# A recurrent scan's decays loaded once to 16 partitions and spread within the chip, with two result buffers in place of three

### What does this kernel compute?

```python
def step(S, inp):
    k, v, q, beta = inp
    kn = k / (jnp.linalg.norm(k, axis=-1, keepdims=True) + 1e-06)
    retrieved = jnp.einsum('bhij,bhj->bhi', S, kn)
    delta = v - retrieved
    S = jnp.tanh(beta[..., None] * S + delta[..., None] * kn[..., None, :])
    Sq = jnp.einsum('bhij,bhj->bhi', S, q)
    out = Sq * jax.nn.silu(Sq)
    return (S, out)
```

### What was edited?

The decays of a step are fetched once, 16 rows of 8 KB, into one of two seed buffers on 16 partitions; a second transfer copies them from there, each row to eight partitions, into the same 1 MB buffer as before. The seed of step t+1 is issued after the copy of step t, once the copy of step t-1 has landed. The decays of steps 0 and 1 are loaded as before, in the first stage. The result ring has two tiles in place of three.

```diff
+SEEDS = 2
+def load_seed(sp, beta_rows, seed, t, seed_in):
+
+    s = t % SEEDS
+    sp.dma_start(seed[:, s], beta_rows[t // STEPS, :, :, t % STEPS].rearrange("n c f -> (n c) f")).then_inc(seed_in[s], 16)
+
+
+def spread_beta(sp, seed, beta, t, s, beta_in):
+
+    rows = seed[:, t % SEEDS].rearrange("q (a f) -> q a f", a=1).broadcast_to([B4 * COPIES, NCELL // COPIES, B8 * E])
+    sp.dma_start(beta[s][:], rows).then_inc(beta_in[s], 16)
...
-    KEEP = 3
+    KEEP = 2
...
+        seed = m.sb("beta_seed", [B4 * COPIES, SEEDS, B8 * E])
+        seed_in = [m.sem(f"seed_in{s}") for s in range(SEEDS)]
...
                     for a in range(2):
                         sp.wait_ge(t_ready[a], t + 1 - AHEAD)
-                load_beta(sp, beta_rows, beta, t, t % AHEAD, beta_in)
-
+                sp.wait_ge(seed_in[t % SEEDS], 16 * (t // SEEDS))
+                spread_beta(sp, seed, beta, t, t % AHEAD, beta_in)
+                if t + 1 < T:
+                    if t > SEEDS:
+                        sp.wait_ge(beta_in[(t - 1) % AHEAD], 16 * ((t - 1) // AHEAD + 1))
+                    load_seed(sp, beta_rows, seed, t + 1, seed_in)
+
+            load_seed(sp, beta_rows, seed, 2, seed_in)
             for t in range(2, AHEAD):
                 ahead(t)
```

### What did one profiled run look like?

The page is one execution under the profiler, slowest core; times in us unless marked ns, Lnnn a source line. Parts: engine busy times, 40 slices in busy tenths (PEclk is TensorE's granted clock), DMA queues, the critical chain, the costliest instruction groups (busy, mean ns, idle before and its releaser), DMA issues. The chain is left out here.

```text
span 859.0 us, 13403 instructions
## 1 busy us (share of the span) xinstructions
PE 645.4 (75%) x4580; PEld 412.5 (48%) x4581; DVE 361.1 (42%) x743; ACT 289.7 (34%) x603; POOL 356.4 (41%) x338
## 2 busy tenths in 40 slices
PE   4988668668787884597788885602999999999930
PEld 4655323223333332465577764501667666666620
DVE  2677745455565563624566753530111111111113
ACT  1433525445555555600344442200222222222200
POOL 3576658778889990025665610053000000000035
PEclk9999969999999996789699997555999999999975
DMA  8364379999999954100000002992010101010014
GB/s 293 101 169 134 102 184 222 218 208 211 213 211 214 221 125 133 50 0 14 3 2 0 0 0 79 417 403 74 19 37 24 37 24 37 24 37 24 25 61 134
DMA packets 52547, 96.27 MB, mean 112 GB/s; under 512 B 17400, under 2 KB 40984, under 8 KB 47512
## 3 DMA queue, kind: packets, MB, share of 16 engines
q1 hardware_dynamic: 50584, 90.46, 39.0%
q0 software_dynamic: 1920, 5.25, 1.9%
HBM read 76.15 MB, written 18.22 MB: 110 GB/s over the span
## 5 line engine op out<-in xcount | busy, mean ns | idle before, releaser
L556 POOL TENSOR_TENSOR new_state<-beta,state 128x1024 f32<-128x1024 f32 x76 | 178.6, 2364 | 36.2 <-DMA beta<-beta_rows 25.0
L602 DVE TENSOR_TENSOR new_state<-new_state,ps 128x1024 f32<-128x1024 f32 x76 | 92.8, 1221 | 89.3 <-POOL new_state L556 47.3
L563 ACT ACTIVATE state<-new_state 128x1024 f32<-128x1024 f32 x76 | 80.3, 1057 | 104.2 <-DVE new_state L602 104.2
L1517 POOL DMA_INDIRECT y_rows<-y_slots,slot_hi x10 | 10.0, 1003 | 240.7 <-PEq L58 237.9
L1475 DVE TENSOR_TENSOR hidden<-ps,gate 128x352 f32<-128x352 f32 x52 | 27.3, 525 | 166.2 <-ACT gate L1459 166.2
L634 PE MATMUL ps<-delta,keys_turned 32*128 32x256 f32 x608 | 56.3, 437 | 35.8 <-DVE delta L597 35.3
L1419 PE MATMUL ps<-expert_wd,hiddenT 128*128 (+1 forms) x312 | 76.8, 388 | 1.0 <-ACT hiddenT L1452 1.0
L1406 PE MATMUL ps<-expert_wg,xT_tile 128*128 x208 | 72.0, 470 | 0.6 <-ACT xT_tile L1443 0.6
L1406 PE MATMUL ps<-expert_wu,xT_tile 128*128 x208 | 71.3, 466 | 0.0
L1419 PEld LDWEIGHTS ps<-expert_wd,hiddenT 128*128 128x128 f32 (+1 forms) x312 | 55.2, 190 | 15.4 <-issue 9.9
L634 PEld LDWEIGHTS ps<-delta,keys_turned 32*128 32x128 f32 x608 | 26.8, 189 | 71.7 <-issue 71.7
(11 more groups left out here) (203 smaller groups left out, 1086.6 us busy)
## 6 DMA issues: line engine op xcount, KB each, us to landing
beta<-beta_rows SPq DMA_DIRECT2D x38, 1024.0 KB, 16.0
expert_wd<-in_wd SPq DMA_DIRECT2D x1, 6144.0 KB, 33.8
expert_wg<-in_wg SPq DMA_DIRECT2D x8, 704.0 KB
expert_wu<-in_wu SPq DMA_DIRECT2D x8, 704.0 KB
beta_rows<-betas SPq DMA_DIRECT2D x40, 128.0 KB, 2.3
tok_x<-in_xT SPq DMA_DIRECT2D x10, 384.0 KB, 4.2
x_slots<-empty_slot SPq DMA_DIRECT2D x1, 3328.0 KB, 11.8
x_tile<-x_slots SPq DMA_DIRECT2D x26, 128.0 KB, 2.0
```

The costliest lines, as they stand in the source:

```text
L556: pool.tensor_tensor(Tb[a][:], beta[t % AHEAD][:, HALF * W * a:HALF * W * (a + 1)], S[a][:], ALU.mult).then_inc(t_ready[a], 1)
L563: act.activation(S[a][:], Tb[a][:], ACT.Tanh).then_inc(s_ready[a], 1)
L602: dve.tensor_tensor(tb, tb, ps[:, U:U + HALF, W * a:W * a + W], ALU.subtract).then_inc(a_ready[a], 1)
```

### How long did it take before?

| | us |
|---|---|
| median of 3 runs (lowest to highest) | 855.11 (853.31 to 861.0) |
| profiled execution, its own time | 860.79 |
| profiled execution, its span | 859.0 |
| PE / POOL / DVE / ACT busy in the span | 645.4 / 356.4 / 361.1 / 289.7 |

### What happened to the run time?

The edit cost 33.1% of the run time.

The changed kernel takes 1140.64 us (median of 4 runs, 1135.36 to 1146.51), beside 856.24 us for the kernel before in the same session: ratio 1.3306, 95% interval 1.3245 to 1.3368. It is 284.4 us slower. Ratios and their intervals come from fast runs alone, without those in a slower state that the chip has at times, and so are not quite the quotients of the medians. The profiled execution took 1143.68 us itself, and its span is 1141.9 us.

What follows compares the result with a forecast made beforehand. GpSimd's multiplication set the scan's 5.7 us step, with transfer engines already full; copy, seed and issue would make it 12.6 us, over 36 loads 248 us more, giving 1105 us, range 930 to 1185.

Steps and rivals of the forecast that it cites:

- What bounds the scan: Scan, about 112 to 326 us: GpSimd's multiplication sets a 5.7 us step; transfer engines 0.96 to 0.97 busy, little slack.
- The pace of a copy: Copy of decays within the chip: narrow source's 0.6 us, scaled as 0.6 x 2 x 8, makes about 10 us.
- The chain: Decay loading in the scan: seed queues behind the copy under way, adding about 2.0 us, and an issue 0.6 us.
- The step that was mis-sized: One step of loading in the scan: copy plus seed plus issue, 12.6 us instead of 5.7.
- The low end: Scan loading: were the copy as fast as the old load, a step takes 7.5 us, the kernel 65 us more.
- The ring: Result buffers in the scan: losing the third costs little, since the calculation waits for decays anyway.
- The way to the other side: Scan copies run at 400 GB/s, seeds overlap, 25 us of waiting go: 830 us; faster by over 1% given 0.06.

### Why was the prediction right, and where it was short?

The forecast was 1105 us, in a range of 930 to 1185; 1140.64 were measured. The main cause of the slowdown is that every step's 1 MB of decays was copied out of 16 neighbouring partitions, which the transfer engines did at 103 GB/s where nothing else ran beside it. All transfers together, they moved about 116 GB/s while busy, against about 219 with the loads from device memory before (215 GB/s at a share of 0.98, from 130 to 300 us). Copies out of partitions 0 to 15 with no waiting for seeds took the kernel to 1051.07 us, 195 us above before; with the waits kept and the same rows put eight partitions apart it took 930.36 us, 210 us below the change.

**What bounds the scan.** The prediction said that the transfer engines were already full and that the calculation had little slack, so that slower loads would show in full. That held: first to last product in the scan went from 208.9 to 491.0 us, the whole of the difference, with each product as long as before.

**The pace of a copy.** The prediction took two earlier transfers of 128 KB, out of 32 and out of 128 partitions, which landed in 2.3 and 1.7 us, read their difference as the price of a narrow source, and scaled it to about 10 us for 1 MB out of 16 partitions. At the 103 GB/s measured, 1.05 MB are 10.2 us. That the size was right is in good part luck. The two transfers differ in other ways too, and one pair is thin ground. Above all, a price scaled up from a difference is what the narrow source adds, and the prediction took it for the whole copy, without the 4.9 us that it gave a load before.

The Trainium skill (SBUF — State Buffer, Door 1: The DMA port swizzle) has the rate of a transfer go by the ports that its partitions reach, and measured 104 GB/s for partitions 0 to 15; the trace agrees, with 103 GB/s in a stretch of one copy. By that section's formula every eighth partition reaches 8 ports, an asymptote of 218 GB/s; the 206 GB/s measured from there lie just below it. But with loads from device memory the engines moved about as much (219 GB/s while busy, other transfers included), so what limits those copies is not shown.

**The chain.** The prediction had a seed queue behind the copy under way, and so added 2.0 us for the seed and 0.6 for an issue to each copy. Landing times show the queueing (12.8 us for a seed's 128 KB, 12.7 for the copy's 1 MB). The chain cost 13.53 - 11.04 = 2.5 us a load on top of the slow copies. Its parts are not those of the sum, so that 2.6 came so close is partly luck: issued 0.64 us behind the copy, the seed landed some 0.7 us after it, not 2.0, and about 1.5 us a load are transfer engines that stand around each copy (0.15 of 13.53 us idle, against 0.05 of 11.04 without the chain).

**The step that was mis-sized.** The sum made a load 10 + 2.6 = 12.6 us; it took 13.53, and 0.93 x 36 = 33 us is nearly all of the 35.6 us by which the forecast was short. The term that was too small is the 10 us for loading without the chain: it took 11.04. It counted the copy alone, and left out what shares the transfer engines with it: the values of a step (48 KB), two result transfers (16 KB each) and some weights for later stages. By an estimate from the rates and shares above, the engines were busy for 0.95 of the 11.04 us, 10.5 us: some 10 for the copy and the rest for the others; another 0.5 us they were idle.

**The low end.** Had the copy run at the rate of the old loads, the prediction gave 7.5 us a step and 65 us more. The rows eight partitions apart came to 7.78 us and 74 us. The same waits over loads from device memory took 9.1 us and 118 us: the chain is dearer there than was thought, with the loads 8.2 us from issue to landing in the median against 7.1.

**The ring.** The prediction gave the third result buffer little weight, because the calculation waits for decays anyway. In the changed kernel ScalarE waited 163.2 us for that ring, and still SyncE's queue, which sets the pace, waited 86.6 us for seeds and 1.5 us for results of the calculation. The smaller ring by itself, with the old loads, took 857.66 us beside 856.42. The changed kernel with three result buffers was not run, so that the ring costs nothing there is read from those waits.

**The way to the other side.** Copies within the chip at some 400 GB/s, for 830 us, did not come about: neither placement passed 219 GB/s while busy. What the change did achieve bought nothing: device memory was read for 43.12 MB instead of 76.15, but the reading was not what the loads waited for once the copies had become the slow part.

### What carries over to other kernels?

When data that one transfer spreads over 128 partitions is to be staged in the chip first, choose the partitions of the staging buffer as carefully as its size: the same 16 rows on neighbouring partitions cost 210 us more here than on every eighth, in the same memory of each partition. Even there the kernel stayed 74 us behind the one that loads straight from device memory, as a load in two hops on one queue waits for its first hop: a seed of 128 KB landed only after the 1 MB copy before it. Issuing the first hop further ahead would be the thing to try; it was not run. And before a long wait is put into a sum, see in the waits of the engine that sets the pace whether it is ever held by it: 163 us of waiting for results did not hold up the loads here.

### What was not expected of the hardware?

- The issue of small transfers became long behind slow copies. Two result transfers of 16 KB held SyncE for 8.73 us in one interval of the changed kernel; behind copies from rows eight partitions apart such pairs took about 4.7 us, behind loads from device memory with the same chain 1.3 to 1.7 us. Why was not tried.
- TensorE's granted clock was lower where it had less to do: 0.96 of 2.4 GHz in the scan before, 0.68 after, and 0.57 in the window from 270 to 310 us, in which TensorE worked 10.35 of 40 us and stood through one wait of 22 us. Its busy time in the scan rose from 167.2 to 205.5 us at about the same number of matmuls. Since SyncE's queue stood for the calculation for only 1.5 us, this cost next to no time in the changed kernel. The rows of the scan before, the scan after and that window:

```profile
112.00:326.00 214.00, 167.20 (x1968) 70.02 (x1968) 119.01 (x152) 108.53 (x151) 178.56 (x76) 0.96 0.91 201
```
```profile
112.00:605.00 493.00, 205.52 (x1956) 82.39 (x1956) 119.12 (x151) 107.24 (x149) 177.54 (x76) 0.68 0.82 96
270.00:310.00 40.00, 10.35 (x80) 4.00 (x80) 4.76 (x6) 4.67 (x7) 9.96 (x5) 0.57 0.81 94
```
